# Attention's transposes four slots behind its scores, with a fourth probability buffer taken from the weight ring

### What does this kernel compute?

```python
x = x + 0.5 * ffn(layernorm(x), w1, w2, w3)      # w quantised to -1, 0, 1; hidden 5632
x = x + attention(layernorm(x), Wq, Wk, Wv, Wo)
x = x + 0.5 * ffn(layernorm(x), w1, w2, w3)
# attention: q, k with rotary embedding, causal softmax(q k^T / sqrt(128)) v, then @ Wo.T
```

### Which lines change?

The distance between scores and transposes is named LAG and is 4 instead of 3. The product with the values moves one slot later with it, and there is one slot more in all. Probabilities have four buffers instead of three; the fourth takes the place of one weight buffer, so that the weight ring has seven, and three instead of four are loaded during the first feed-forward block. The output projections begin one slot later, with a step of 1.2 slots instead of 1.25 (4.7 instead of 4.8 in the last query tile).

```diff
--- before.py
+++ after.py
@@ -34,7 +34,8 @@
 INVSQ = 1.0 / math.sqrt(HD)
 FG = FC // 4
 NSTEP = NTT * NH * TSUB
-NSLOT = NSTEP + 4 + D // 512 * TSUB
+LAG, NP = 4, 4
+NSLOT = NSTEP + LAG + 1 + D // 512 * TSUB
 LN2, LN3 = 16, 32
 NDB = D // 512
 EPS = 1e-5
@@ -150,7 +151,7 @@
         if t < NTT - 1:
             for u in range(TSUB):
                 norm(s0 + (3 * u if t == 0 else 2 + 6 * u), LN2 + (t + 1) * TSUB + u)
-            project(o, s0 + 5, 1.25)
+            project(o, s0 + LAG + 2, 1.2)
             if t == 0:
                 project(kvq(1), s0 + 14, 2)
             else:
@@ -158,11 +159,11 @@
         else:
             for u in range(TSUB):
                 norm(s0 + 8 + 8 * u, LN3 + u)
-            project(o[:12], s0 + 5, 4.8)
+            project(o[:12], s0 + LAG + 2, 4.7)
             project(o[12:], s0 + NH * TSUB, 1)
     for db in range(NDB):
         for u in range(TSUB):
-            put(NSTEP + 4 + db * TSUB + u, "O", NTT - 1, db, u)
+            put(NSTEP + LAG + 1 + db * TSUB + u, "O", NTT - 1, db, u)
     return slots
 
 
@@ -236,13 +237,13 @@
     AQO = [at("AQO%d" % i, 48 + 16 * i, NH * TT, BF16) for i in range(2)]
     PT = at("PT", 80, T128 * TT, BF16)
     SSB = [at("SSB%d" % i, 96 + 8 * i, S, F32) for i in range(2)]
-    PP = [at("PP%d" % i, 112 + 4 * i, S, BF16) for i in range(3)]
+    PP = [at("PP%d" % i, kb, S, BF16) for i, kb in enumerate((112, 116, 120, 186))]
     ROPE = at("ROPE", 124, 2 * TT, F32)
     KST = [at("KST%d" % i, 128 + i, TT, BF16) for i in range(2)]
     SC1 = [at("SC1_%d" % i, 130 + 2 * i, TT, F32) for i in range(2)]
     SC2 = [at("SC2_%d" % i, 134 + 2 * i, TT, F32) for i in range(2)]
     RES = [at("RES%d" % i, 138 + 8 * i, 4 * 512, F32) for i in range(2)]
-    WA = [at("WA%d" % i, kb, D, BF16) for i, kb in enumerate((156, 160, 182, 186, 164, 168, 172, 176))]
+    WA = [at("WA%d" % i, kb, D, BF16) for i, kb in enumerate((156, 160, 182, 164, 168, 172, 176))]
 
     HFM = [at("HFM%d" % i, 16 * i, DC * TT, BF16) for i in range(2)]
     HID2 = at("HID2", 32, FC * TT, BF16)
@@ -349,7 +350,7 @@
     s_yr = sems("s_yres", 3)
     s_ys = sems("s_ystore", 3)
     s_xn = sem("s_xn")
-    s_wa = sems("s_wa", 8)
+    s_wa = sems("s_wa", 7)
     s_rope = sem("s_rope")
     s_f = sem("s_item")
     s_kqev = sem("s_kqev")
@@ -424,17 +425,18 @@
             x_no["L", LN2 + u, b] = len(x_read)
             x_read.append((s_lnev, 2 * (LN2 + u) + b + 1))
     for n in range(-1, NSLOT):
-        if n - 4 >= 0 and (n - 4) % 4 == 3 and n - 4 < NSTEP:
-            g_no["AV", (n - 4) // 4] = len(g_read)
+        m = n - LAG
+        if m >= 1 and m % 4 == 0 and m <= NSTEP:
+            g_no["AV", m // 4 - 1] = len(g_read)
             n_av += 1
             g_read.append((s_avev, n_av))
-        if 0 <= n - 3 < NSTEP:
-            for b in range(len(nblocks(n - 3))):
-                x_no["P", n - 3, b] = len(x_read)
-                if by_dve(n - 3, b):
-                    x_read.append((s_ped, ped_end[n - 2]))
+        if 0 <= m < NSTEP:
+            for b in range(len(nblocks(m))):
+                x_no["P", m, b] = len(x_read)
+                if by_dve(m, b):
+                    x_read.append((s_ped, ped_end[m + 1]))
                 else:
-                    x_read.append((s_pea, pea_end[n - 3] + b + 1))
+                    x_read.append((s_pea, pea_end[m] + b + 1))
         for it in items(n):
             if it[0] == "LT":
                 for b in range(2):
@@ -472,8 +474,8 @@
         n = wa_first[w] - 6
         if k:
             n = max(n, wa_issue[k - 1])
-        if k >= 8:
-            n = max(n, item_slot[wa_last[wa_use[k - 8]]])
+        if k >= 7:
+            n = max(n, item_slot[wa_last[wa_use[k - 7]]])
         assert n <= wa_first[w]
         wa_issue.append(n)
     LN_AT = (8, 16, 24, 32)
@@ -554,9 +556,9 @@
 
     def sync_wa(e, k):
         w = wa_use[k]
-        if k >= 8:
-            e.wait_ge(s_f, wa_last[wa_use[k - 8]] + 1)
-        e.dma_start(out=WA[k % 8][:, :], in_=qd_t[w[0]][w[1], :, :]).then_inc(s_wa[k % 8], 16)
+        if k >= 7:
+            e.wait_ge(s_f, wa_last[wa_use[k - 7]] + 1)
+        e.dma_start(out=WA[k % 7][:, :], in_=qd_t[w[0]][w[1], :, :]).then_inc(s_wa[k % 7], 16)
 
     def sync_rope(e, t):
         if t > 0:
@@ -635,11 +637,11 @@
             if p == NPASS - 2:
                 for i in range(2):
                     e.wait_ge(s_cd[i], 16 * NCAST // 2)
-                for k in range(4):
+                for k in range(3):
                     sync_wa(e, k)
         e.wait_ge(s_dn, NPASS * FG)
         sync_rope(e, 0)
-        k = 4
+        k = 3
         for n in range(-1, NSLOT):
             while k < len(wa_use) and wa_issue[k] <= n:
                 sync_wa(e, k)
@@ -709,7 +711,7 @@
 
         e.wait_ge(s_rc, m + 1)
         for b, (k0, rn) in enumerate(nblocks(m)):
-            e.tensor_scalar(out=PP[m % 3][:, k0 * 128:(k0 + rn) * 128], in0=PP[m % 3][:, k0 * 128:(k0 + rn) * 128],
+            e.tensor_scalar(out=PP[m % NP][:, k0 * 128:(k0 + rn) * 128], in0=PP[m % NP][:, k0 * 128:(k0 + rn) * 128],
                             scalar1=rs2[:, m % 2:m % 2 + 1], scalar2=1.0,
                             op0=ALU.mult, op1=ALU.mult).then_inc(s_nrm, 1)
 
@@ -847,8 +849,8 @@
         ws = []
         for w in weights_of(it):
             k = wa_no[w]
-            e.wait_ge(s_wa[k % 8], 16 * (k // 8 + 1))
-            ws.append(WA[k % 8])
+            e.wait_ge(s_wa[k % 7], 16 * (k // 7 + 1))
+            ws.append(WA[k % 7])
         return ws
 
     def pe_kq(e, it):
@@ -915,7 +917,7 @@
             wait_x_free(e, ("P", m, b))
             for k in range(rn):
                 tr = e.transpose(x_bank(("P", m, b))[:, k * 128:(k + 1) * 128],
-                                 PP[m % 3][:, (k0 + k) * 128:(k0 + k + 1) * 128], idn[:, :])
+                                 PP[m % NP][:, (k0 + k) * 128:(k0 + k + 1) * 128], idn[:, :])
             tr.then_inc(s_pt, 1)
 
     def pe_av(e, hh):
@@ -984,10 +986,11 @@
         for n in range(-1, NSLOT):
             if 0 <= n < NSTEP:
                 pe_scores(e, n)
-            if n >= 4 and (n - 4) % 4 == 3 and n - 4 < NSTEP:
-                pe_av(e, (n - 4) // 4)
-            if 0 <= n - 3 < NSTEP:
-                pe_turn(e, n - 3)
+            m = n - LAG
+            if m >= 1 and m % 4 == 0 and m <= NSTEP:
+                pe_av(e, m // 4 - 1)
+            if 0 <= m < NSTEP:
+                pe_turn(e, m)
             for it in items(n):
                 if it[0] == "LT":
                     pe_lnt(e, it[1])
@@ -1087,11 +1090,11 @@
     def act_exp(e, m):
         klen = step(m)[3]
         e.wait_ge(s_scev, chunk0[m + 1])
-        if m >= 3:
-            e.wait_ge(s_pt, blk0[m - 2])
+        if m >= NP:
+            e.wait_ge(s_pt, blk0[m - NP + 1])
         if m >= 2:
             e.wait_ge(s_rc, m - 1)
-        e.activation(out=PP[m % 3][:, 0:klen], in_=SSB[m % 2][:, 0:klen], func=AF.Exp, scale=-1.0,
+        e.activation(out=PP[m % NP][:, 0:klen], in_=SSB[m % 2][:, 0:klen], func=AF.Exp, scale=-1.0,
                      bias=mxn2[:, m % 2:m % 2 + 1], accum_out=sums2[:, m % 2:m % 2 + 1]).then_inc(s_exp, 1)
 
     def act_av(e, hh):
@@ -1179,10 +1182,11 @@
                     e.wait_ge(s_r1[i], stores_in_slot(NPASS, 3, i))
             if 0 <= n - 1 < NSTEP:
                 act_exp(e, n - 1)
-            if n >= 4 and (n - 4) % 4 == 3 and n - 4 < NSTEP:
-                act_av(e, (n - 4) // 4)
-            if 0 <= n - 3 < NSTEP:
-                act_turn(e, n - 3)
+            m = n - LAG
+            if m >= 1 and m % 4 == 0 and m <= NSTEP:
+                act_av(e, m // 4 - 1)
+            if 0 <= m < NSTEP:
+                act_turn(e, m)
             for it in items(n):
                 if it[0] == "LA":
                     act_sqrt(e, it[1])
@@ -1381,8 +1385,8 @@
                 dve_scores(e, n)
             if 0 <= n - 1 < NSTEP:
                 dve_recip(e, n - 1)
-            if 0 <= n - 3 < NSTEP:
-                dve_turn(e, n - 3)
+            if 0 <= n - LAG < NSTEP:
+                dve_turn(e, n - LAG)
             for it in items(n):
                 if it[0] == "LA":
                     dve_la(e, it[1])
```

### What does the profiler show before the change?

One profiled execution on the slowest core, in us unless ns is written; L12 is line 12 of the kernel. 1 busy time (PEld: TensorE's weight loads), 2 busy tenths in 40 slices (PEclk: granted clock), 3 DMA queues, 4 the chain that ended last, 5 costly groups with the idle time before them and its releaser, 6 DMA issues.

```text
span 5272.6 us, 67714 instructions; the slowest of 8 cores (5244.1 to 5272.6 us)
## 1 busy us (share of the span) xinstructions
PE 4768.1 (90%) x24022; PEld 2236.8 (42%) x24022; DVE 1561.3 (30%) x2849; ACT 1348.0 (26%) x1841; POOL 747.8 (14%) x872
## 2 busy tenths in 40 slices
PE   0389999999989999968989877899999999999999
PEld 0144444444433444434444434344444444444444
DVE  1442322466750100134555566311011101100000
ACT  5444432100001210044556677211001101100000
POOL 0000000011110000234444644200000000000000
PEclk9889999999999999989999989999999999999999
DMA  8677674767789996333424111432332242233223
GB/s 278 227 250 274 257 261 176 271 237 271 267 305 330 322 306 200 120 116 109 164 96 144 58 63 43 168 96 84 108 124 90 77 141 96 84 110 106 77 87 104
DMA packets 251973, 883.30 MB, mean 168 GB/s; under 512 B 27136, under 2 KB 27264, under 8 KB 207744
## 3 DMA queue, kind: packets, MB, share of 16 engines
q1 hardware_dynamic: 205248, 710.14, 40.3%
q0 software_dynamic: 46400, 168.84, 8.1%
HBM read 726.83 MB, written 152.04 MB: 167 GB/s over the span
## 4 chain that ended last, share of the span: by engine, by line
PE 79%; DMA 8%; issue 4%; DVE 3%; ACT 3%; SPq 2%; DVEq 0%; POOL 0%; ACTq 0%; POOLq 0%
PE PSF L819 15%; PE PSF L1014 8%; PE PSF L1010 8%; PE PSF L1036 8%; PE PSG L819 7%; PE PSG L860 5%; PE PSF L977 5%; PE PSG L1036 4%; PE PSG L1010 4%; PE PSG L1014 4%; DMA WS<-w 3%; PE PSG L889 3%; DMA WR<-Qw 2%; PE PSG L977 2%; PE PSG L931 2%
## 5 line engine op out<-in xcount | busy, mean ns | idle before, releaser
L819 PE MATMUL PSF<-HT,WR 128*128 128x512 bf16 x3776 | 831.2, 381 | 7.6 <-DVE WR L1280 4.8
L819 PEld LDWEIGHTS PSF<-HT,WR 128*128 128x128 fp8e4 x3776 | 370.8, 98 | 457.8 <-issue 16.7
L977 PE MATMUL PSF<-WR,HID 128*128 128x512 fp8e4 x1936 | 495.1, 384 | 33.9 <-DMA WR<-Qw 29.2
L1036 PE MATMUL PSF<-W3R,HID 128*128 128x512 fp8e4 x1848 | 472.6, 379 | 0.0
L1014 PE MATMUL PSF<-HFM,W 128*128 128x512 bf16 x1888 | 426.8, 379 | 0.0
L1010 PE MATMUL PSF<-HFM,W 128*128 128x512 bf16 x1888 | 426.7, 379 | 0.0
L819 PE MATMUL PSG<-HT,WR 128*128 128x512 bf16 x1856 | 411.4, 380 | 1.3 <-ACT HT L1063 1.3
L712 POOL TENSOR_SCALAR PP<-PP,rs 128x1024 bf16<-128x1024 bf16 (+7 forms) x384 | 338.8, 891 | 462.2 <-DVE rs L1303 460.7
L1094 ACT ACTIVATE PP<-SSB,mxn 128x128 bf16<-128x128 f32 (+15 forms) x256 | 307.1, 1200 | 41.7 <-DVE rs L1303 40.2
L1202 ACT ACTIVATE SIG<-PSF 128x512 bf16<-128x512 f32 x118 | 70.5, 597 | 931.9 <-PE PSF L1010 931.8
L977 PEld LDWEIGHTS PSF<-WR,HID 128*128 128x128 bf16 x1936 | 190.1, 99 | 271.8 <-issue 54.8
(11 more groups left out here) (109 smaller groups left out, 4996.0 us busy)
## 6 DMA issues: line engine op xcount, KB each, us to landing
WS<-w SPq DMA_DIRECT2D x255, 1024.0 KB, 9.4
W<-Qw SPq DMA_DIRECT2D x352, 256.0 KB, 2.9
WR<-Qw SPq DMA_DIRECT2D x176, 256.0 KB, 15.8
W3R<-Qw SPq DMA_DIRECT2D x176, 256.0 KB, 2.9
XN<-R SPq DMA_DIRECT2D x32, 1024.0 KB, 5.9
WA<-Qwq SPq DMA_DIRECT2D x64, 512.0 KB, 3.4
WA<-Qwo SPq DMA_DIRECT2D x64, 512.0 KB, 5.6
Qw<-WR POOLq DMA_DIRECT2D x88, 256.0 KB, 6.1
```

The source lines that it names most:

```text
L819: mm = e.matmul(BANK[i % 6], w[:, k * 128:(k + 1) * 128], HT[:, k * S + tt * TT:k * S + (tt + 1) * TT], start=(k == 0), stop=(k == DC - 1))
L977: mm = e.matmul(bk[u], HID[:, f0 + u * 128:f0 + (u + 1) * 128], WR[L % 8][:, fi * 512:(fi + 1) * 512], start=(fg == 0 and fi == 0), stop=( ...
L1036: mm = e.matmul(bk[u], HID2[:, f0 + u * 128:f0 + (u + 1) * 128], W3R[L % 8][:, fi * 512:(fi + 1) * 512], start=(fg == 0 and fi == 0), stop ...
```

### How fast was the old version?

| | |
|---|---|
| median of three runs | 5275.49 us (5269.97 to 5708.66) |
| the profiled execution's own time | 5274.14 us |
| its span on the slowest core | 5272.6 us |
| TensorE matmul busy | 4768.1 us (90%) |
| VectorE busy | 1561.3 us (30%) |
| ScalarE busy | 1348.0 us (26%) |
| GpSimd busy | 747.8 us (14%) |
| granted TensorE clock, mean of the cores | 0.975 to 0.977 |
| TensorE busy, 2200 to 2300 us | 60.19 us of 100, clock 0.83 |
| TensorE busy, 3015 to 3340 us | 252.13 us of 325, clock 0.94 |
| TensorE busy, 3340 to 3435 us | 81.47 us of 95, clock 0.95 |

### Did it help?

New time over old: 1.0062, so slower.

| | before | after |
|---|---|---|
| undisturbed runs on this chip | 5268.56 to 5276.41 us | 5298.9, 5302.07, 5313.89 us |
| ratio, 95% interval | | 1.0062 [1.0047, 1.0077] |
| attention, median core (table below) | 1265.8 us | 1295.0 us |

The kernel is slower by 0.62%, about 33 us of 5275 us. In many executions, of either kernel, one die shows a lower granted clock and all its cores are late; those are left out here, and of the profiled execution after, which is one of them, only cores 0 to 3 are used (5269.9 to 5303.1 us, clock 0.972 to 0.976).

A forecast was written before the change was run, and what follows sets the result against it. In attention, TensorE works through slots in order, held up by short waits on other engines. Sum: 5275.5 - 6 (GpSimd waits) + 5 (start) + 8 (group changes) + 3 (tail), about 5285 us; range 5258 to 5312, 98% within 2%.

The forecast's parts named there:

- Start of attention, 5 us: Start of attention: fourth value weight comes only after the first feed-forward half, behind the rotary tables; about 5 us of idle TensorE.
- Eight group changes in tiles 1 and 2, 1 us net each, 8 us: Query tiles 1 and 2: late fourth weights at eight group changes cost 1 us net each after slack, 8 us.
- the slack that the prediction counted on: Query tiles 1 and 2: some 2 us of scores and transposes to cover each group change's weight load.
- The tail, 3 us: Tail: four group changes, mostly swallowed by residual-block waits already holding the projections; 3 us lost.
- the cover of 12.9 us: Tail: residual-block waits of 8.66 and 4.25 us, claimed to swallow most of the new weight waits.
- The saving of 6 us from waits on GpSimd's rows: Attention: of 32.6 us of transposes waiting for GpSimd's normalised row, 6 us saved; most sit in tile 0's first slots.
- The strongest way to the other side: Attention: extra slot absorbs all 32.6 us of GpSimd waits and weight loads hide in idle time; about 5243 us, no separate chance.

### Why was the prediction right in its outcome and wrong in most of its terms?

The time was forecast at 5285 us, slower by about 10 us and within 2%; the undisturbed runs lie at 5298.9 to 5313.89 us, ratio 1.0062, about 33 us slower. The direction held, and the range of 5258 to 5312 us held for two of the three runs and their median, 5302.07 us. The sum was some 23 us short, and the terms explain why. In what follows steps 0 to 64 are query tile 0, and each further tile has 64 steps; the "ring" is that of the weight buffers, the "tail" what follows the last scores, "distance" the number of slots from scores to transposes, and a "group" four V or four O items that read the same four weights.

**The main cause is the weight ring of seven buffers.** Eight buffers hold the weights of two groups and seven do not: the fourth weight of a group can be loaded only when the group before is done, and TensorE stands for what nothing covers: in the tail the whole load, 3.19 + 0.35 us on core 3. With the eighth buffer put back into the changed kernel attention fell from 1295.0 to 1253.5 us; with it taken from the kernel before it rose from 1265.8 to 1302.3 us, and the time by 0.78%. This was foreseen as the cause, but the prediction gave it 5 + 8 + 3 = 16 us. Its three terms:

- *Start of attention, 5 us.* The fourth value weight comes only after the first feed-forward half. Measured: 6.6 us of waiting and 1.7 us for slow matmuls behind it, 8.3 us. The right wait, 3 us too small.
- *Eight group changes in tiles 1 and 2, 1 us net each, 8 us.* This was mis-sized for the changed kernel: 13.4 + 7.7 = 21.1 us between seven and eight buffers at distance four. At distance three, with the items in their old slots, the same buffer cost 6.4 + 0.4 = 6.8 us there (267.5 against 261.1 us, 316.0 against 315.6), near the 8. So the slack that the prediction counted on was there in the slots that it read, and the new slots left less of it. On core 3 the changed kernel has seven weight waits in these two tiles, 17.6 us in all, and behind some of them the clock adds to it. Tile 1 (timeline of TensorE after):

```profile
2520.66 3.61 PE L891 MATMUL PSG<-WA,AQO 128*128 128x512 bf16 x16 [2.87 <-DMA WA<-Qwo]
...
2545.11 3.61 PE L891 MATMUL PSG<-WA,AQO 128*128 128x512 bf16 x16 [1.85 <-DMA WA<-Qwo]
...
2569.07 5.30 PE L880 MATMUL PSG<-WA,H2T 128*128 128x512 bf16 x16 [2.81 <-DMA WA<-Qwv]
...
2575.04 3.62 PE L880 MATMUL PSG<-WA,H2T 128*128 128x512 bf16 x16
```

  The stand of 2.81 us is followed by an item of 5.30 us, where the next takes 3.62: 1.7 us more than the wait itself. Behind the stands of 2.87 and 1.85 us nothing is added.
- *The tail, 3 us, as waits for the residual blocks would swallow the rest.* They were swallowed, but there was less of them to swallow with than was read. The 8.66 + 4.25 = 12.9 us are those of core 2, the most of any core; on the other seven they are 1.8 to 8.3 us. With seven buffers the weight waits in the tail are 16.3 us on core 2 and 3.61 + 5.20 + 5.05 = 13.9 us on core 3, where the residual blocks had cost 5.6 us. Behind them come slow matmuls: four groups of 64 take 16.2 to 16.6 us on core 2 where 64 took about 14.0 (13.97 us on core 3 before). Between seven and eight buffers the tail differs by 11.7 us at distance four and by 18.7 us at distance three. The step that failed is the cover of 12.9 us, which was taken from one core, and the slow matmuls behind a wait, which were left out.

**The saving of 6 us from waits on GpSimd's rows.** That most of these waits (32.6 us) would only change their name was right: they are gone from the list, waits of 10.8, 10.2 and 7.5 us for VectorE stand there. The 6 us did not come: the first 16 steps take 63.5 us for 62.6, and with eight buffers 62.2 at distance four for 62.8 at distance three. And the prediction has no term for what else the new slots do. The new slots moved four stretches by 8 to 13 us each. At equal ring (eight) and equal probability buffers the move to distance four costs 12.2 us from step 16 to 64 and gives 13.1 + 8.7 + 7.9 = 29.7 us in the tiles after; with 3.4 us more in the tail the net is 14.2 us. Neither needs the distance: with distance three, the projections and layernorms one slot earlier and the output projections at the same step as at distance four, attention takes 1254.7 us, as against 1253.5 us at distance four. The loss is the values product falling into the same slots as the K and Q items; with these items one slot later the stretch went from 136.9 back to 125.0 us.

In tiles 1 and 2 the gain of the places with eight buffers and the loss of the ring at distance four (13.1 against 13.4 us, 8.7 against 7.7 us) cancel almost to nothing, which is why the trace before and the trace after, laid side by side, show no change there (261.1 and 262.4, 315.6 and 314.9 us). The split depends on which half is undone first: with seven buffers the new slots give only 5.1 and 1.1 us there (267.5 to 262.4, 316.0 to 314.9). Over all of attention it is 41.5 us for the ring less 14.2 us for the slots, with 1.9 us between the kernel before and the same with four probability buffers (1265.8 and 1267.7 us, within the spread of the cores); or, the other way, 36.5 us for the ring less 7.3 us for the slots (1302.3 to 1295.0). Both ways give 29.2 us, and in both the ring is much the larger part.

That the range held is in part luck. With the ring shortened and nothing else changed the time rose by 0.78%, to about 5316 us, above the range; the gain of the new slots, for which there was no term, brought it back in.

*The strongest way to the other side*, 5243 us if the waits on GpSimd vanished and the loads hid, did not come: the loads did not hide, and the waits changed their name. The kernel with eight buffers and the K, Q and V items of the second tile one slot later did reach 5243.62 us in one run, but by other means.

What stays open: which of the moved items (output projections, layernorm transposes or K and Q), or the shorter step of the output projections, brings the gain in tiles 1 to 3. They were changed together in every run. Open too is why the shorter ring costs 21.1 us in tiles 1 and 2 in the new slots and 6.8 us in the old; no run has the old slots with only the step changed.

### What carries over to other kernels?

A ring is not measured by how many buffers it has but by how many groups fit into it. Where an item needs four tiles at once, the step from eight buffers to seven takes away the second group, and each group change can then show as much as the whole load (3.19 + 0.35 us in the tail), or nothing where other work covers it, as in tile 2 of the kernel before with seven buffers. The Trainium skill (Trainium Kernel Development and Optimization, Best Practices) asks to double-buffer so that DMA and compute overlap; here the unit to double is the group, and that is worth 41.5 us of attention in the changed kernel and 36.5 us in the kernel before.

In a schedule by slots, a change of distance also changes who shares a slot with whom. Look at what stands between a producer and its consumer in TensorE's order before and after. Moving the fillers by one slot at distance three gave or took 7 to 14 us in each stretch, as much as the move to distance four did. Whether it needs the fourth probability buffer is not shown, as the run had it.

When a stretch shows no difference, it can hold two. Undo one half of the change to see, and then the other half: here the ring was worth 21.1 us in two tiles with the new slots and 6.8 us with the old. And a wait that is to cover another is read on every core: it was 12.9 us on one and 1.8 to 8.3 us on the rest.

### What was not expected of the hardware?

A short stand of TensorE can cost more than its length, and its length alone does not tell whether it will. On core 3 of the changed kernel 16 matmuls took 5.30 instead of 3.62 us after 2.81 us of waiting, and 3.61 us after 2.87 us of waiting in the same tile. The windows of that core inside these two items (PE, PEld, DVE, ACT, POOL busy, granted clock, DMA share, GB/s):

```profile
2570.10:2573.40 3.30, 3.30 (x9) 1.22 (x8) 0.00 (x0) 0.00 (x0) 0.00 (x0) 0.50 0.78 304
2520.70:2524.10 3.40, 3.40 (x16) 1.50 (x17) 2.03 (x4) 2.16 (x4) 1.01 (x1) 1.00 0.86 335
```

The granted clock was 0.50 in the one, 1.2 of 2.4 GHz, and 1.00 in the other. On core 1 a stand of only 2.01 us was followed by 5.30 us, and on core 3 one of 1.85 us by 3.61 us. Of the seven weight waits of core 3 in tiles 1 and 2, 1.85 to 2.87 us long, four had the lower clock behind them. So each such wait costs itself and between nothing and 1.7 us more.
